# Eight row maxima of the global attention moved ahead of the second half's splits, and the q cast moved ahead of the k projection's copy

### What does this kernel compute?

```python
xn = _layernorm(x)                                   # (4, 1024, 128)
s = L0_attn(xn)                                      # cumulative attention
g = silu(L0_ffn(xn))                                 # 8 experts, 2 loops
x = x + s * g
xn = _layernorm(x)
...
x = xn + pos_encoding
Q, K, V = proj(Wq, bq), proj(Wk, bk), proj(Wv, bv)   # 16 heads, d_k 8
logits = einsum('bhqd,bhkd->bhqk', Q, K) / scale * scale_matrix
attn = softmax(logits, axis=-1)                      # over 1024 keys
out = einsum('bhqk,bhkd->bhqd', attn, V) * factor
...
g = silu(L1_ffn(xn))                                 # 2 layers, windowed attention
x = x + s * g
```

### Which lines change?

Eight maxima (0 to 7) are computed earlier: four pairs of matmuls go ahead of the second half's projections (0 to 3) and between k's projection and the values (4 to 7). Their products lie in banks 4 to 7, each used twice, and TensorE waits for the last expert product's read (`ym`). On VectorE the eight reductions stand before, between and behind the splits, the `values_in` of the second half behind `third`, and the clearing of `mtop` ahead of all. On ScalarE the first cast of q stands ahead of k's copy out of its bank, in both halves. The number of instructions does not change but for the waits.

```diff
--- before.py
+++ after.py
@@ -39,6 +39,7 @@
 MAXIMA = BLOCKS * MPB
 ROWS = GH * QB // P
 AHEAD = 2 * MPB + 2
+EARLY_MAX = 8
 HL, DL, WIN = 8, 64, 64
 INNER = HL * DL
 HID = W * 4 * 2 // 3
@@ -295,7 +296,7 @@
 
         def ring_bank(m):
 
-            return m % 8 if m < maxima_by(0) else 5 + m % 3
+            return 4 + m % 4 if m < EARLY_MAX else m % 8 if m < maxima_by(0) else 5 + m % 3
 
         ring_last, bank_user = [], {}
         for m in range(MAXIMA):
@@ -623,12 +624,13 @@
                     act.wait_ge(S["q_ps"], hf + 1)
                     act.activation(qkf[:, 0], PS[:, up_bank("q", hf, 0), :], ACT.Identity, bias=bqc, scale=cq)\
                         .then_inc(S["qkf"], 1)
+                    act.wait_ge(S["qkf"], 2 * hf + 1)
+                    act.copy(qk3[:, 0, 0, cols], qkf[:, 0]).then_inc(S["bf1"], 1)
                     act.wait_ge(S["k_ps"], hf + 1)
                     act.activation(qkf[:, 1], PS[:, up_bank("k", hf, 0), :], ACT.Identity, bias=res["bk"][:, 0:1])\
                         .then_inc(S["qkf"], 1)
-                    for qk in range(2):
-                        act.wait_ge(S["qkf"], 2 * hf + qk + 1)
-                        act.copy(qk3[:, qk, 0, cols], qkf[:, qk]).then_inc(S["bf1"], 1)
+                    act.wait_ge(S["qkf"], 2 * hf + 2)
+                    act.copy(qk3[:, 1, 0, cols], qkf[:, 1]).then_inc(S["bf1"], 1)
 
                 def second_part(hf):
 
@@ -1066,9 +1068,9 @@
                                       bc(res["bv"].rearrange("p (h c) -> p h c", c=DK), [P, 4, H1, DK], 1), ALU.add)\
                         .then_inc(S["vaug"], 1)
 
-                def rest(hf):
-
-                    for qk in range(2):
+                def rest(hf, which=range(2)):
+
+                    for qk in which:
                         dve.wait_ge(S["bf1"], 2 * hf + qk + 1)
                         dve.tensor_tensor(qkr[:, qk], qkf[:, qk], qk3[:, qk, 0, HALF * hf:HALF * hf + HALF], ALU.subtract)\
                             .then_inc(S["r1"], 1)
@@ -1117,16 +1119,27 @@
                 gate(1)
                 placed(1)
                 values_in(0)
-                rest(1)
-                values_in(1)
-                third(1)
                 link(dve.memset(mtop[:], 0.0))
-                for m in range(MAXIMA):
+
+                def maximum(m):
+
                     blk, t, s, hf = max_at(m)
                     j = 2 * s + m % 2
                     dve.wait_ge(S["mx_ps"], m + 1)
                     dve.tensor_reduce(mxp[:, blk % 2, j, t, hf:hf + 1], PS[:, ring_bank(m), :], AX, ALU.max)\
                         .then_inc(S["mx"], 1)
+
+                for m in range(4):
+                    maximum(m)
+                rest(1, (0,))
+                maximum(4)
+                rest(1, (1,))
+                third(1)
+                maximum(5)
+                values_in(1)
+                for m in range(6, MAXIMA):
+                    maximum(m)
+                    blk = max_at(m)[0]
                     if m + 1 == maxima_by(blk):
                         dve.wait_ge(S["mx"], m + 1)
                         dve.tensor_reduce(mtop[:, blk % 2, 0:ROWS], mxp[:, blk % 2].rearrange("p j t f -> p (j t) f"),
@@ -1571,18 +1584,13 @@
                             values_of(0)
                         down(k, e)
 
-                rows_of(1)
-                project(1)
-                values_of(1)
-                pe.wait_ge(S["vaug"], 2)
-                pe.wait_ge(S["qkf"], 4)
-
                 def maxima(lo, hi):
 
                     for m in range(lo, min(hi, MAXIMA), 2):
                         blk, t, s, hf = max_at(m)
                         g, q4 = blk // 4, blk % 4
                         if m == 0:
+                            pe.wait_ge(S["ym"], 2 * LOOPS * E)
                             pe.wait_ge(S["qs_early"], 16 * 4)
                         if m == MPB:
                             pe.wait_ge(S["qs_loaded0"], 16 * 4)
@@ -1598,6 +1606,14 @@
                                KS[rows, g, s, HALF * hf:HALF * hf + HALF], tile_position=(64 * r, 0))\
                                 .then_inc(S["mx_ps"], 1)
 
+                rows_of(1)
+                maxima(0, 4)
+                project(1)
+                maxima(4, EARLY_MAX)
+                values_of(1)
+                pe.wait_ge(S["vaug"], 2)
+                pe.wait_ge(S["qkf"], 4)
+
                 def to_tokens(i):
 
                     pe.wait_ge(S["on"], HALVES - 1 + i)
@@ -1615,7 +1631,7 @@
                                  tile_position=(0, MOVED))
                     ins.then_inc(S["ob_ps"], 1)
 
-                maxima(0, ahead(0))
+                maxima(EARLY_MAX, ahead(0))
                 for n in range(STEPS + 3):
                     if n < STEPS:
                         blk, kt = n // T, n % T
```

### Where does the old version spend its time?

The page is one execution under the profiler, slowest core; times in us unless marked ns, Lnnn a source line. Parts: engine busy times, 40 slices in busy tenths (PEclk is TensorE's granted clock), DMA queues, the critical chain, the costliest instruction groups (busy, mean ns, idle before and its releaser), DMA issues.

```text
span 2541.7 us, 48858 instructions
## 1 busy us (share of the span) xinstructions
PE 2104.5 (83%) x18320; PEld 1239.1 (49%) x18320; DVE 1937.2 (76%) x4239; ACT 1425.5 (56%) x2610; POOL 602.2 (24%) x480
## 2 busy tenths in 40 slices
PE   5996889787799598877889958887788995898877
PEld 3674233556467333364647723336464762334645
DVE  7756997786755799778685679976778458997776
ACT  4343676747334277674733437767463343785755
POOL 2622001331253100224034210031505330004040
PEclk9997899898899799989889969998998996999989
DMA  4002100110000210101000030010100002001010
GB/s 151 1 1 75 30 9 14 25 26 13 18 1 1 75 32 6 22 19 32 13 9 1 1 88 19 9 32 7 32 13 9 1 18 72 19 11 32 5 32 21
DMA packets 63892, 63.25 MB, mean 25 GB/s; under 512 B 22000, under 2 KB 49200, under 8 KB 63152
## 3 DMA queue, kind: packets, MB, share of 16 engines
q1 hardware_dynamic: 60472, 57.27, 9.0%
q10 hardware_dynamic: 3192, 2.90, 0.4%
HBM read 24.68 MB, written 15.01 MB: 16 GB/s over the span
## 4 chain that ended last, share of the span: by engine, by line
PE 44%; DVE 36%; ACT 13%; issue 5%; DMA 1%; SPq 0%; DVEq 0%; ACTq 0%
PE PS L1376 41%; DVE arena L1128 17%; ACT arena L743 7%; DVE arena L1230 2%; PE PS L1686 2%; DVE s_at L1205 1%; DVE arena L1198 1%; DMA tmp<-xf 1%; ACT arena L690 1%; PE PS L1394 1%; DVE tmp L1205 1%; ACT tmp L697 1%; DVE arena L1317 1%; ACT arena L751 1%; ACT x_in L757 1%
## 5 line engine op out<-in xcount | busy, mean ns | idle before, releaser
L1376 PE MATMUL PS<-arena 128*32 128x256 f32 (+5 forms) x11328 | 803.7, 329 | 168.1 <-DVE arena L1128 78.4
L1376 PEld LDWEIGHTS PS<-arena 128*32 128x32 f32 (+5 forms) x11328 | 371.1, 120 | 601.0 <-DVE arena L1128 306.7
L1128 DVE TENSOR_REDUCE arena<-PS 128x1 f32<-128x512 f32 x1024 | 639.5, 683 | 21.5 <-PE PS L1376 21.3
L690 ACT ACTIVATE arena<-PS 128x1024 f32<-128x1024 f32 x512 | 519.4, 1028 | 198.2 <-PE PS L1376 197.7
L651 ACT ACTIVATE arena<-PS 128x512 f32<-128x512 f32 x256 | 150.8, 598 | 245.1 <-PE PS L1376 245.0
L1376 PEld LDWEIGHTS PS<-w2e,arena 128*128 128x128 f32 x2048 | 246.0, 192 | 50.1 <-issue 49.8
L1091 DVE TENSOR_TENSOR arena<-PS,arena 128x512 f32<-128x512 f32 x128 | 86.4, 689 | 214.5 <-PE PS L1376 214.1
L1376 PE MATMUL PS<-w2e,arena 128*128 128x128 f32 x2048 | 247.5, 275 | 0.1
L743 ACT ACTIVATE arena<-PS,arena 128x128 f32<-128x128 f32 x512 | 231.2, 551 | 22.0 <-DVE arena L1267 21.9
L502 POOL TENSOR_TENSOR zz<-zz,arena 128x512 f32<-128x512 f32 x104 | 135.4, 1302 | 271.1 <-DVE arena L1091 242.6
L1376 PE MATMUL PS<-wqkv,arena 128*128 128x512 f32 x384 | 176.0, 597 | 25.5 <-ACT arena L725 21.7
(11 more groups left out here) (303 smaller groups left out, 3268.4 us busy)
## 6 DMA issues: line engine op xcount, KB each, us to landing
arena<-arena SPq DMA_DIRECT2D x120, 128.0 KB, 2.3
scr_q<-arena SPq DMA_DIRECT2D x40, 128.0 KB, 2.4
scr_k<-arena SPq DMA_DIRECT2D x40, 128.0 KB, 2.4
arena<-scr_k SPq DMA_DIRECT2D x24, 200.0 KB
arena<-scr_q SPq DMA_DIRECT2D x24, 192.0 KB
scr_m<-arena SPq DMA_DIRECT2D x256, 1.0 KB
x_in<-in_x SPq DMA_DIRECT2D x5, 512.0 KB, 4.5
arena<-scr_m SPq DMA_DIRECT2D x128, 2.0 KB
```

Of the source, the lines that this page charges most:

```text
L690: act.activation(pb[:, n % 8], pair(2 * (n % 2)), ACT.Exp).then_inc(S["p"], 1)
L1128: dve.tensor_reduce(mxp[:, blk % 2, j, t, hf:hf + 1], PS[:, ring_bank(m), :], AX, ALU.max)\
L1376: return pe.matmul(o, w, v, start=start, stop=stop, **kw)
```

### What were the times without the change?

| what | value |
|---|---|
| time, median of 3 | 2544.21 us (2542.67 to 2545.5) |
| profiled execution, its own time | 2543.82 us |
| its span | 2541.7 us |
| PE busy | 2104.5 us (83%) |
| DVE busy | 1937.2 us (76%) |
| ACT busy | 1425.5 us (56%) |

### What was predicted before the run?

VectorE was taken to set the end, through 24 maxima in each image. Its ninth maximum 2.8 us earlier, less some 0.7 us waiting for loads, left 2.0 us an image; 4 x 2.0 = 8 us gave 2536.5 us, range 2531 to 2544.

### What happened to the run time?

| | before | after |
|---|---|---|
| time, median of 6 runs | 2545.23 us (2542.67 to 2546.13) | 2533.65 us (2529.68 to 2535.69) |
| span of the profiled execution | 2541.7 us | 2531.8 us |
| PE, DVE, ACT busy | 2104.5, 1937.2, 1425.5 us | 2094.0, 1934.7, 1425.6 us |

A forecast was written before the change was run, and what follows sets the result against it.

The forecast's parts named there:

- main mechanism: Eight maxima, 4.8 us of reductions, go into VectorE's 6.35 us idle stretch before the splits; ninth maximum 2.8 us earlier.
- The part given back: The 17th maximum waits some 0.7 us for the second half's loads, leaving 2.0 us gained an image.
- The delay of the projections: Early matmuls before the q projection and the values, about 2 us, delay k's projection roughly 0.5 us, values 1.6 us.
- Later steps should shift as a whole: Steps behind the changed stretch move by the same gain in each of four images: 4 x 2.0 = 8 us.
- The strongest rival: Delayed k projection holds up splits, writes, loads by 1 us or more; 17th maximum later, about 2548 us; slower 0.05.

### Why was the prediction right, and where it was off?

The forecast was 2536.5 us, 8 us faster, in a range of 2531 to 2544. Measured were 2533.65 us against 2545.23, 11.6 us faster. Side and range were right, and so was the main mechanism. One of its steps and one of its assumptions were not.

Marks are given in us behind the placing, VectorE's sum of the second half's tokens and the position table, which starts the stretch that the change touches, in the second image where nothing else is said. The loads bring the second half's stacks of q and k back from DRAM. A block's top is VectorE's reduction over its finished maxima; that of the first block follows the 24th maximum.

**The main cause, shown.** VectorE's serial work behind the placing set the time, and it held an idle stretch of 6.35 us, while 24 reductions of 0.60 us stood behind it. Doing some of these reductions inside that stretch is what made the kernel faster. Two kernels show it that have the same early matmuls and the old order of casts: where VectorE reduces the products early, the time was 2535.41 us; where nothing reads them and VectorE reduces as late as before, 2544.36, with 2543.64 for the kernel before. The cast of q ahead of k alone took 2543.85 us. Four reductions are enough: with four early maxima and the cast the kernel took 2530.86 us. The cast and the early matmuls together, without the early reductions, were not run.

**The part given back: right in kind, mis-sized in its terms.** Forecast was that VectorE reaches the ninth maximum 2.8 us sooner, that the loads come 1.0 us sooner, and that the 17th maximum therefore waits about 0.7 us for them. Measured from the placing, the ninth maximum came 3.77 us sooner (+11.87 instead of +15.64), the loads 1.42 us sooner (+17.35 instead of +18.77), and the wait was 1.25 us. With two of the twelve writes moved ahead the loads came 0.61 us sooner still and the wait fell to 0.66 us. The errors offset one another: the top of the first block came 2.00, 2.43, 2.02 and 2.16 us sooner in the four images, 8.6 us in all, where 8 were forecast. That this sum came so near is in part luck. The forecast drew no conclusion from the wait for the second four maxima: with only four early, the top of the first block came at +23.01 us against +22.90 with eight. Beyond four the first block's top is set by the cast, the writes' issues of 0.60 us each, and two transfers of about 3.1 us. The Trainium skill, "DMA: Bandwidth & Descriptors", section "Anatomy of one DMA — SWDGE (gpsimd) path", puts most of the fixed cost of about 2 us of a transfer issued by GpSimd down to the receipt of its write. The writes here are issued by the sync engine; the last took 3.07 us from issue to landing, and no run here splits it.

**The delay of the projections: wrong in three of four images.** The early matmuls were to take about 2 us and to delay k's projection by 0.5 us and the values by 1.6 us. They took 1.04 and 0.61 us. They did delay q's matmuls (+2.83 instead of +2.60), but k's then ran in 1.02 us instead of 1.91, k's product was copied at +6.14 us instead of +6.42, and the values' matmuls began at +6.09 instead of +6.18. The granted clock rose to 1.00 sooner, at +4.5 us instead of +8.1; with the early matmuls TensorE worked on without a break behind the transposes, where before it had stood idle for 0.67 us ahead of q's matmuls. In the first image the clock rose at +6.9 us (+7.6 before), k's matmuls still took 1.91 us, k's product was copied 0.22 us later than before and the values began 1.04 us later: there the forecast delay came, smaller than forecast. The cast of q, forecast 0.5 us sooner, began at +5.61 instead of +7.00, 1.39 us sooner.

**"Later steps should shift as a whole": the step that failed.** A third of the gain arose behind the first block's top, where the forecast had every step shift unchanged. In the second image of the kernel before, TensorE's granted clock was 0.50, its 1.2 GHz level, from 11.5 to 45.6 us behind the placing, around the first attention steps, and its matmuls stand in the chain there. In the second, third and fourth image the change made this stretch end at 38.6 to 38.8 us, and the way from the first block's top to the fourth block's top fell by 1.24, 1.37 and 1.28 us. In the first image it ended at 41.0 instead of 41.8 us, and the same way grew by 0.55 us. The four ways add to 3.3 us gained. The profiled span fell by 9.9 us: 8.6 us by the tops of the first block, 3.3 us by these ways, less 1.0 us that were lost ahead of the first placing, where the change does not act, and about 1.0 us in the images' later stages, most of it (0.8 us) in the first. Each of the last three images gained 3.3 to 3.6 us, the first 0.6 us. An image in which the clock rises sooner does not always end sooner, though: with the early matmuls alone the same way fell by 0.58 us, and the image was no shorter (624.80 us against 624.64). The Trainium skill, "TensorE: Matmul & The Clock Gate", section "What's actually happening", says that the same kernel can show a different number of slow matmuls from run to run. Here this was seen between the images of one run: k's matmuls took 1.91 us in the first and 1.02 in the second.

**The strongest rival.** The forecast named a delayed k projection that would hold up the splits, the writes and the loads, 2548 us. It did not come: the loads were in 1.42 us sooner behind the placing, and 1.16 us sooner in the first image, in which k was late. The cast ahead of k does most of this: alone it brought the loads to the same +17.35; taken back, with the maxima still early, the loads were in 0.87 us later and so was the top of the first block.

**What stays open.** Why the gains add up to whole images as they do. The pitch of an image, from its placing to the next one's, lay between 621.0 and 621.4 us or between 624.1 and 624.9 us in all eight kernels, and in some first images between 623.1 and 623.7, whatever the differences within. So it is not known how large a gain at the first block's top must be before an image gets shorter: 0.76 us gave nothing, 1.56 us gave 3.4 us. That the clock's moments of change absorb or enlarge the gains is read from the traces, not proved by a run that holds the clock fixed.

### What carries over to other kernels?

An idle stretch of the engine that sets the time is worth filling from the work right behind it, if operands and banks are there. Fill only as much as it takes until the next wait sets the end: here four reductions of 0.60 us did it, and the next four only met a load that came no sooner. Look for what decides that next wait (here the order of two casts, the sync engine's issues and the transfers), and don't count on a shift of under a microsecond to reach the end where TensorE's clock changes on the way.

### What did the hardware show that was not expected?

- Matmuls that nobody reads made the ones behind them faster: with four small ones ahead of the projections, k's took 1.02 us instead of 1.91 in the second image, and with four more behind it the first maximum came 0.68 us sooner (0.22 us later in the first image). The kernel was no faster for it (2544.36 us against 2543.64).
- The pitch of an image hardly follows gains below a microsecond. With the cast alone the last block's top came 1.17 us sooner and the pitch was 0.19 us longer: the low clock behind the attention lasted from +236.8 to +247.0 us, 10.2 us, where before it was +240.2 to +247.0, 6.8 us. The three us that begin 237 us behind the placing, before and with the cast alone (third from the end, the granted clock):

```profile
1090.67:1093.67 3.00, 1.10 (x8) 0.84 (x8) 2.83 (x5) 2.24 (x4) 2.12 (x2) 1.00 0.18 42
```

```profile
1089.69:1092.69 3.00, 1.94 (x8) 1.57 (x8) 2.63 (x5) 1.95 (x5) 3.00 (x2) 0.50 0.19 44
```

- With two writes moved ahead and eight early maxima the first top came 0.60 us sooner than in the changed kernel and the pitch was the same within 0.02 us. In the third image the first top came even 1.11 us sooner, but the low clock around the first steps lasted until +42.2 instead of +38.8 us, the fourth block's top came 0.22 us later, and the pitch was 621.35 us instead of 621.21.
- Gains that were larger (2.0 to 2.4 us at the first block's top) came out larger still, 3.3 to 3.6 us, in three of four images. In the second image the low clock behind the attention lasted 6.8 us as before, but from +236.6 to +243.4 us.
- One write's issue of 128 KB held the sync engine for 0.60 us; seven of these in a row stand in the chain of the faster kernel.
